# A graph-attention block: adjacency rows turned in pairs, x turned as f32, scores ahead of the seq products

## The diff under test

Adjacency rows are loaded in pairs (rows 2p and 2p+1 on one partition). VectorE joins them as f16 numbers, first row + 256 times the second, with the sum; ScalarE sums the first row alone. 16 turns and two copies as 16-bit numbers, both on ScalarE, write two bytes at once. x is normed four tiles ahead in rings of four; its ReLU is taken once, as f32, turned as f32, and split behind the turn by ScalarE (high) and VectorE (low). ScalarE, in place of VectorE, copies the seq products out. The scores of a tile go ahead of its seq products, which lag by up to five steps; four tiles of scores share a bank. The maximum of `W_seq` over partitions goes through a matmul in place of GpSimd's reduction. x comes in four loads, adjacency in eight, `W_seq` first; `W_out` comes after `s1row`; the flags of empty rows go through DRAM. The first head's values are made in two parts, 12 tiles and 4. Two smaller pieces lie in the main part: the values of a head are scaled by two instructions, and `layer2_scales` comes one head later.

```diff
+        SEQ_STEPS = [1, 2, 3, 5, 6, 8, 9, 11, 12, 14, 15, 16, 17, 18, 19, 20]
+        A_STEPS = SEQ_STEPS[-1] + 1
+        WA_STEP = 4
+        SCORE_STEPS = [max(u + 1, WA_STEP + 1) for u in range(NT)]
+        S1T_STEPS = [SCORE_STEPS[4 * c + 3] for c in range(NT // 4)]
+        PACK_STEPS = [3, 5, 7, 9, 11, 13, 15, 17]
+        PREP_STEP = SCORE_STEPS[-1]
+        MOST = 12
...
+            def x_load(c):
+                if c >= 2:
+                    sp.wait_ge(h_ready, 4 * c - 4)
+                sp.dma_start(xs[:, c % 2], x.rearrange("(c t p) n -> c p t n", p=P, t=4)[c]).then_inc(x_in[c % 2], 16)
+            def adj_load(t):
                 if t >= 2:
+                    sp.wait_ge(adj_packed, t - 1)
+                    sp.wait_ge(adj_deg, t - 1)
+                sp.dma_start(adjf[:, t % 2], adj.rearrange("(t p r) n -> t p r n", p=P, r=2)[t]).then_inc(adj_in[t % 2], 16)
...
+            x_load(1)
+            adj_load(0)
+            adj_load(1)
+            x_load(2)
+            adj_load(2)
+            x_load(3)
+            for t in range(3, NP):
+                adj_load(t)
...
-                pool.tensor_tensor(h16[:, t % 2, 1], hf[:, t % 2], h16[:, t % 2, 0], ALU.subtract).then_inc(hlow_ready, 1)
...
+            def degrees(t):
+                act.wait_ge(adj_in[t % 2], 16 * (t // 2 + 1))
+                act.activation(wqflat, adjf[:, t % 2, 0], ACT.Copy, accum_out=deg[:, t:t + 1]).then_inc(adj_deg, 1)
+            def high_halves(t):
...
+                act.activation(hT(t)[:, 0].rearrange("p c n -> p (c n)"), bank[t % 2][:], ACT.Copy).then_inc(hT_high, 1)
+            def keep_seq(u):
...
+                act.activation(seqh[:, u, :, 0:DH], heads_of(bank[2 + u % 2][:]), ACT.Copy, scale=pc("ws_back")).then_inc(seq_done, 1)
+            def keep_adjacency(t):
+                for half, (full, done) in enumerate(((adjp_lo, adjT_lo), (adjp_hi, adjT_hi))):
+                    act.wait_ge(full, t + 1)
+                    act.activation(adjT16[:, 8 * half:8 * half + 8, t * P:(t + 1) * P], bank16[5 + half], ACT.Copy, scale=MONE
+                                   ).then_inc(done, 1)
...
+            for s in range(A_STEPS):
+                for c in at_step(S1T_STEPS, s - 1):
+                    copy_s1T(c)
+                if s + 1 < NT:
+                    relu(s + 1)
+                for t in at_step(PACK_STEPS, s):
+                    degrees(t)
+                if s < NT:
+                    high_halves(s)
+                for u in at_step(SEQ_STEPS, s - 1):
+                    keep_seq(u)
+                for t in at_step(PACK_STEPS, s - 1):
+                    keep_adjacency(t)
+                if s == PREP_STEP + 1:
+                    exponentials()
+            first = list(act_tiles(0, 0))
+            value_high(0, slice(0, MOST), scaled_most, high_most)
+            act.wait_ge(s1row_in[0], 16)
+            act.wait_ge(negs_ready, 2)
+            mask(0, first[0])
+            keep_seq(NT - 1)
...
+            def low_halves(t):
+                dve.wait_ge(hT_high, t + 1)
+                dve.tensor_tensor(hT(t)[:, 1].rearrange("p c n -> p (c n)"), bank[t % 2][:],
+                                  hT(t)[:, 0].rearrange("p c n -> p (c n)"), ALU.subtract).then_inc(hT_ready, 1)
+            def pack(t):
+                dve.wait_ge(adj_in[t % 2], 16 * (t // 2 + 1))
                 if t >= 2:
+                    dve.wait_ge(adjp_hi, t - 1)
+                dve.scalar_tensor_tensor(packed[:, t % 2], adjf[:, t % 2, 1], PAIR, adjf[:, t % 2, 0], ALU.mult, ALU.add,
+                                         accum_out=dsum[:, t:t + 1]).then_inc(adj_packed, 1)
...
+            scale_weights()
+            statistics(0)
+            statistics(1)
+            weights_low()
+            for s in range(A_STEPS):
+                if s + 2 < NT:
+                    statistics(s + 2)
+                if s < NT:
+                    low_halves(s)
+                if s == WA_STEP - 2:
                     times_a1()
+                if s == WA_STEP - 1:
                     score_columns(0)
+                if s == WA_STEP:
                     score_columns(1)
                     split_score_columns()
+                for t in at_step(PACK_STEPS, s):
+                    pack(t)
+                for c in at_step(S1T_STEPS, s):
+                    keep_scores(c)
+                for t in at_step(PACK_STEPS, s):
+                    fix_empty(t)
+                if s == PREP_STEP:
+                    prepare()
+                if s == PREP_STEP + 2:
+                    scale_factors()
...
+            pe.matmul(bank[7][:, 0:P], pc("ws_part").to_broadcast([P, P]), identf[:], start=True, stop=True
+                      ).then_inc(ws_max_ready, 1)
+            for s in range(A_STEPS):
+                if s < NT:
+                    transpose_h(s)
+                for u in at_step(SCORE_STEPS, s):
+                    scores(u)
+                for t in at_step(PACK_STEPS, s - 1):
+                    transpose_adjacency(t)
+                for u in at_step(SEQ_STEPS, s):
+                    sequence(u)
+                for c in at_step(S1T_STEPS, s):
+                    transpose_scores(c)
```

More of the change, by code:

```diff
@@ L66, in gat_block_kernel @@
     QB = NT // NB
-    HB = 4
+    HB = 8
+    LB = 4
+    NP = NT // 2
+    PAIR = 256.0
+    MONE = float(MONE8)
     ACT_OF = [[3, 3, 3, 2], [3, 3, 3, 2]]
@@ L110, in gat_block_kernel @@
         gmaxes = sb("gmaxes", [P, H], F32)
-        deg = sb("deg", [P, NT], F32)
+        deg = sb("deg", [P, NP], F32)
+        dsum = sb("dsum", [P, NP], F32)
+        pairs = sb("pairs", [P, NP, 2], F32)
+        fixes = sb("fixes", [P, NP], F32)
         empty = sb("empty", [P, NT], F32)
@@ L114, in gat_block_kernel @@
         par = sb("par", [P, 40], F32)
[L115 to L120, removed]
+        lnst = sb("lnst", [P, LB, 6], F32)
+        lnmv = sb("lnmv", [P, LB, 2], F32)
+        lnve = sb("lnve", [P, LB], F32)
+        lnrs = sb("lnrs", [P, LB], F32)
+        lnrq = sb("lnrq", [P, LB], F32)
+        lnnm = sb("lnnm", [P, LB], F32)
         def carver(start):
@@ L234, in gat_block_kernel, with score_bank, at_step @@
         block = ctx.enter_context(nc.Block())
[L238 to L248, removed]
+        SEQ_STEPS = [1, 2, 3, 5, 6, 8, 9, 11, 12, 14, 15, 16, 17, 18, 19, 20]
[6 more added lines that the diff above has]
+        MOST = 12
+        def score_bank(c):
+            return bank[4 + 3 * (c % 2)]
+        def at_step(table, step):
+            return [i for i, st in enumerate(table) if st == step]
         C_STEPS = NT + 8
@@ L335, in norm_scalars, with times_a2 @@
                 pool.tensor_scalar(lnnm[:, b:b + 1], lnmv[:, b, 0:1], r[:, b:b + 1], -1.0, ALU.mult, ALU.mult).then_inc(nm, 1)
-            def value_products():
-                pool.wait_ge(wseq_scaled, 1)
+            def times_a2(c):
+                wv = wseq[:, :, 0:D].rearrange("p c (h d) -> p c h d", h=H)
+                pool.wait_ge(wseq_scaled, 2)
                 pool.wait_ge(arow_in, 32)
[L341 to L344, removed]
+                pool.tensor_tensor(prods[1][:, c], wv[:, c], arow[:, 1:2, :].to_broadcast([P, H, DH]), ALU.mult).then_inc(prod1, 1)
             links = [0]
@@ L376, in _, with value_low @@
             for t in range(NT):
[L377 to L388, removed]
-                pool.tensor_tensor(h16[:, t % 2, 1], hf[:, t % 2], h16[:, t % 2, 0], ALU.subtract).then_inc(hlow_ready, 1)
-                if t == 1:
-                    value_products()
+                if t >= LB:
+                    pool.wait_ge(h_ready, t - LB + 1)
+                norm_scalars(t, LB, H_SCALE, stats_ready, ve_done, rstd_done, None, nm_ready)
+                if 3 <= t < 3 + KC:
+                    times_a2(t - 3)
             pool.wait_ge(maxes_ready, 1)
             pool.partition_all_reduce(gmaxes[:], maxes[:], P, RMAX).then_inc(gmax_ready, 1)
[L397 to L401, removed]
+            def value_low(h, tiles, high, done):
+                pool.wait_ge(high, h + 1)
+                pool.tensor_tensor(values[:, h % 2, :, 1, tiles], vtmp[:, h % 2, :, tiles], values[:, h % 2, :, 0, tiles],
+                                   ALU.subtract).then_inc(done, 1)
+            value_low(0, slice(0, MOST), high_most, staged_most)
+            pool.wait_ge(staged_most, 1)
             for h in range(H):
-                value_low(h)
+                value_low(h, slice(0 if h else MOST, NT), high_ready, staged)
                 if h == 0:
@@ L438, in _ @@
                         pool.wait_ge(h2_ready, u - 1)
-                    norm_scalars(u, 1.0, cstats_ready, cve, crs, crq, cnm)
+                    norm_scalars(u, 2, 1.0, cstats_ready, cve, crs, crq, cnm)
         @block.scalar
         def _(act):
[L444 to L469, removed]
@@ L470, in _, with relu @@
-            act.wait_ge(prep_dve, 1)
-            act.activation(expab[:], expab[:], ACT.Exp).then_inc(prep_exp, 1)
```

(173 more changed lines are left out.)

230 lines of the change are left out of this document (89 added, 141 removed).

## The program it belongs to

```python
h = maximum(layernorm(x), 0)
seq = (h @ W_seq).reshape(N, 16, 32)
score1 = einsum('nhd,d->hn', seq, a1);  score2 = einsum('nhd,d->hn', seq, a2)
scores = leaky_relu(score1[:, :, None] + score2[:, None, :], 0.2) + (1 - adj) * -65500
hidden = einsum('hij,jhd->ihd', softmax(scores), seq).reshape(N, 512)
x = x + elu(hidden @ W_out + b_out)
h = maximum(layernorm(x), 0)
# then a layer with quantised h and weights (support_q), aggregated as adj @ support_q
x = x + ...
```

## The kernel as it stood

| | us |
|---|---|
| median of 3 runs (lowest to highest) | 676.82 (676.77 to 677.63) |
| the profiled execution's own time | 677.82 |
| its span in the profile | 676.0 |
| TensorE, matmuls busy | 574.8 (85%) |
| VectorE busy | 558.1 (83%) |
| ScalarE busy | 499.4 (74%) |
| GpSimd busy | 166.8 (25%) |

### Profiler output for the unedited kernel

How to read it: one execution, slowest core, us unless ns; L and a number is a source line. 1 busy time by engine, 2 the same in 40 slices (tenths; PEclk the granted TensorE clock), 3 DMA queues, 4 the chain that set the end, 5 groups by cost and what they waited for, 6 DMA issues and landing times.

```text
span 676.0 us, 21676 instructions
## 1 busy us (share of the span) xinstructions
PE 574.8 (85%) x9669; PEld 480.2 (71%) x9669; DVE 558.1 (83%) x674; ACT 499.4 (74%) x384; POOL 166.8 (25%) x195
## 2 busy tenths in 40 slices
PE   0469994595989899989899999899889889999998
PEld 0345662585989899989899999899889735444443
DVE  2799995489999998999998999989997459996322
ACT  3569983999999899689899799987780157886100
POOL 2545440401211220211221223220220145452000
PEclk9989998696999989999999999999999989999999
DMA  7467862011011011211011011011006000000222
GB/s 231 159 219 258 293 234 102 27 65 63 3 65 65 4 66 64 66 64 65 3 66 65 3 65 64 4 65 65 2 4 228 25 0 2 1 1 1 93 79 78
DMA packets 14528, 51.18 MB, mean 76 GB/s; under 512 B 2272, under 2 KB 2528, under 8 KB 10336
## 3 DMA queue, kind: packets, MB, share of 16 engines
q1 hardware_dynamic: 14432, 49.72, 20.6%
HBM read 45.39 MB, written 4.33 MB: 74 GB/s over the span
## 4 chain that ended last, share of the span: by engine, by line
DVE 44%; PE 25%; ACT 12%; issue 12%; DMA 3%; POOL 2%; SPq 1%; DVEq 0%; POOLq 0%; ACTq 0%
DVE region L735 12%; DVE region L743 10%; ACT region L512 10%; PE bank L966 8%; PE bank L949 8%; DVE sums L752 5%; PE bank L953 4%; PE bank L921 2%; DVE sums L765 2%; DVE vtmp L779 2%; DMA region<-in_x 2%; DVE vparts L856 1%; DVE region L824 1%; DVE lnst L826 1%; DVE region L836 1%
## 5 line engine op out<-in xcount | busy, mean ns | idle before, releaser
L949 PE MATMUL bank<-vparts,region 128*128 128x132 f16 x4096 | 372.5, 223 | 52.3 <-DVE sums L752 26.9
L949 PEld LDWEIGHTS bank<-vparts,region 128*128 128x128 fp8e4 x4096 | 368.3, 97 | 55.0 <-issue 55.0
L953 PE MATMUL bank<-vparts,adjT 128*128 128x66 f16 x4096 | 371.9, 194 | 0.0
L953 PEld LDWEIGHTS bank<-vparts,adjT 128*128 128x128 fp8e4 x4096 | 366.5, 98 | 0.0
L512 ACT ACTIVATE region<-s1row,sharps 128x2048 fp8e4<-128x2048 f32 x176 | 334.9, 1988 | 1.6 <-DMA s1row<-s_rows 1.6
L743 DVE TENSOR_TENSOR region<-region,adjT 128x2048 uint32<-128x2048 uint32 x64 | 147.5, 2305 | 13.8 <-ACT region L512 12.8
L400 POOL TENSOR_TENSOR vparts<-vtmp,vparts 128x1056 f16<-128x1056 f32 x16 | 63.4, 3965 | 280.0 <-ACT vparts L482 265.2
L735 DVE TENSOR_SCALAR region<-s1row,negs 128x2048 uint8<-128x2048 f32 x80 | 126.5, 1598 | 2.8 <-DMA s1row<-s_rows 2.8
L752 DVE TENSOR_REDUCE sums<-bank 128x132 f32<-128x264 f32 x128 | 49.1, 421 | 19.6 <-PE bank L953 19.6
L966 PE MATMUL bank<-region,adjT 128*128 128x512 f16 x256 | 56.1, 379 | 0.0
L1017 PE MATMUL bank<-wout,region 128*128 128x512 f16 x192 | 46.9, 396 | 0.0
(11 more groups left out here) (129 smaller groups left out, 564.0 us busy)
## 6 DMA issues: line engine op xcount, KB each, us to landing
region<-in_adj SPq DMA_DIRECT2D x16, 1024.0 KB, 5.1
s1row<-s_rows SPq DMA_DIRECT2D x16, 1024.0 KB, 4.7
region<-in_x SPq DMA_DIRECT2D x16, 256.0 KB, 3.2
region<-in_x SPq DMA_DIRECT2D x4, 1024.0 KB, 9.8
out_x<-s1row SPq DMA_DIRECT2D x16, 256.0 KB, 2.0
region<-in_L_gnn_W_seq SPq DMA_DIRECT2D x1, 1024.0 KB, 7.9
vparts<-in_L_gnn_W_out SPq DMA_DIRECT2D x1, 1024.0 KB, 8.7
vparts<-in_L_gnn_weight SPq DMA_DIRECT2D x1, 1024.0 KB, 5.5
```

Source lines behind the costliest of these rows:

```text
L949: pe.matmul(bank[b][:, q * HC:(q + 1) * HC], masks[:, j % SLOTS, key, tile], vparts[:, j % 2, key, :], start=key == 0 and q == 0, stop=Fal ...
L953: ins = pe.matmul(bank[b][:, q * HC + 2 * C:(q + 1) * HC], adjT8[:, key, tile], vparts[:, j % 2, key, 2 * C:HC], start=False, stop=key == ...
```

## Forecast, written ahead of the run

No single engine limits the front; the order of things does. First turn near 16 us, 17 steps to last scores near 92, then 10.4 us of products: first mask near 102; 676.8 - 15 = 662 us, range 651 to 671.

## On the chip

New time over old: 1.0103, so slower.

The changed kernel takes 685.11 us (median of 4 runs, 681.17 to 688.49) where the kernel before takes 676.8 us (675.12 to 677.63): a ratio of 1.0103, 95% interval 1.0067 to 1.0139. It is slower by 1%, some 8 us: little, but the interval lies wholly above 1. 15 us faster had been forecast. The profiled execution took 688.49 us with a span of 686.7 us, the longest of the four.

A forecast was written before the change was run, and what follows sets the result against it.

The forecast's parts named there:

- 15 us faster: Whole kernel: the first mask comes earlier, 676.8 - 15 = 662 us; chance of faster 0.87.
- the forecast of 102 us: End of the front part: the first mask starts near 102 us, where before it started at 117.62.
- 17 steps of 4.4 to 4.6 us: Front part, from the first turn of x near 16 us: these steps put the last scores near 92.
- 8.9 us on ScalarE: Front part: ScalarE's work per pair of tiles, 2.1 + 2.0 + 1.6 + 1.6 + 1.6 us, 4.4 a tile.
- the forecast had them near 92: Front part: the last scores come near 92 us, after 17 steps of 4.4 to 4.6 us.
- The first turn of x: Start of the front: without GpSimd's low half and reduction it comes near 16 us, about 9 us earlier.
- the two estimated copies: Front part: the high half and the seq copy, added on ScalarE, at 0.8 us each.
- the f32 turns: Front part, PE: turns in f32 cost more, while half of the adjacency turns are saved.
- a shift of the first mask reaches the end: From the first mask ScalarE's masks lead, so its shift should reach the end almost whole.
- 10.4 us had been allowed: Behind the last scores: four products left over, 10.4 us, hide trips that took 9.2 us after the last product.
- The other way it was to end slower: Front part: adjacency buffers and loads in lockstep, 85 us from 20, first mask at 122, 681 us; slower 0.09.

## Afterwards

### Why the prediction was wrong

**The main cause.** The change was to bring the first mask, from which the main part runs, 15 us earlier, and brought it 3.6 us later (121.2 us instead of 117.6), because two instructions stand in the wrong place in the program order of their engines. TensorE turned an adjacency pair ahead of seq products (those of a tile with `W_seq`) that were ready, and sat idle for about 3 us a pair until VectorE had packed it (joined its two rows) and fixed it (added one for rows with no neighbour). ScalarE summed the degrees of a pair, 2.0 us, ahead of the high half of a tile, which VectorE's program has ahead of the packing. With these two orders exchanged and nothing else changed, the kernel took 670.7 us instead of 685.1, and the first mask came at 106.5 us: 14.7 us earlier, for a gain of 14.4 us in the medians (2.05% by the ratios to the kernel before, 1.0103 and 0.9898, which is 13.9 us). TensorE's order alone gave 681.3 us, ScalarE's alone 676.8. Of the 19 us by which the first mask missed the forecast of 102 us, the two orders are thus 14.7, and the wait behind the scores, below, most of the rest.

**The step that failed** was the length of a step: "17 steps of 4.4 to 4.6 us", taken from the work of the busiest engine in a pair of tiles, 8.9 us on ScalarE. What set it was the ring of waits through the engines, longer than any engine's work: packing 2.3, fixing with its small instructions 1.3, turns 1.1, seq products 2.6, degree pass 2.0, high half, low half and the gaps between them, 11.5 us a pair as measured, 5.7 a step. ScalarE was busy for 6.9 us of these 11.5, TensorE for 7.6, VectorE for 6.0. That the packing, on an engine busy half of the time, was in the ring is shown by a run that packed only 128 of 2048 columns in six pairs: 2.0 us less for each, and the first mask 10.7 us earlier. With the two orders exchanged the pair took 8.4 us and the last scores were ready at 92.7 us, where the forecast had them near 92. That this comes so close is partly luck: ScalarE was busy for 6.8 of these 8.4 us, so its sum of 8.9 was too high (the high half took 0.59 us and the seq copy 0.69 where 0.8 each had been estimated, and only six tiles' seq products fell into four pairs), and TensorE was the busiest engine there, with 7.1. So the passes fitted into the forecast's time; that they would overlap was assumed and not read from the program.

The Trainium skill, "PSUM — Partial Sum Buffer", section "Engine vs sequencer instructions", says that the queues of ScalarE, VectorE and GpSimd are strictly first in, first out, and that TensorE's matmuls start in program order. The traces agree: seq products that were ready stood behind 13.9 us of waits ahead of the turns between 45 and 110 us, and 2.6 us when they went first, with both orders exchanged.

**TensorE's clock** made it worse. From 45 to 90 us the granted clock was 0.84 to 0.89 of 2.4 GHz on the mean, where the kernel before had 1.00. TensorE had sat idle for 3.0 us up to 60.1 us, and from 60 to 65 us it had 0.51, so nearly all at the lower level, 1.2 GHz (the window's columns are those of the windows above; then two pieces of the chain):

```profile
...
60.00:65.00 5.00, 4.89 (x24) 2.86 (x25) 2.44 (x7) 1.94 (x2) 2.02 (x6) 0.51 0.54 197
...
```

```profile
...
60.10 1.89 PE bank L1045 x16
61.99 4.09 PE bank L1024 x12
...
```

The 16 turns of a pair took 1.9 us there instead of 1.1, and the 12 seq products 4.1 instead of 2.6. At 95.25 us it was 1.9 and 3.6. By these rows the clock is worth an estimated 4 of the 46 us that four pairs took, 1 us of 11.5. With both orders exchanged the clock was 0.89 to 0.95 from 45 to 90 us. The Trainium skill, "TensorE: Matmul & The Clock Gate", section "HAM oscillation — how this bites in real kernels", describes such a swing between the two levels where waits fall between groups of products; the trace agrees in kind, with a wait for another engine in place of a wait for a load.

**What was right.** The first turn of x was forecast near 16 us and came at 14.8. Single passes cost what the rows had given, the two estimated copies somewhat less, and the f32 turns cost no more than the f16 ones had. Also right was that a shift of the first mask reaches the end, between kernels with the same main part: 14.7 us earlier there in one trace of each, 13.9 at the end by the ratios. With TensorE's order alone it was 3.0 and 4.9, with ScalarE's alone 8.3 and 7.6, with the short packing 10.7 and 9.8.

**What was missed behind the scores.** 10.4 us had been allowed from the last scores to the first mask, for the seq products of four tiles, which were to hide the two trips of the scores through DRAM. It was 14.9 us, and 13.7 with both orders exchanged: the turn of the last scores waits behind a pair's turns and a tile's products, and then ScalarE's first mask stands behind the copy of the 15th tile's products though its row has landed. In the change as made the row was there at 117.8 us, the mask started at 121.2.

**The other way it was to end slower** was that loads run in lockstep with their two buffers, for 681 us. The direction came out so, at 685, and not the reason: neither the packing nor the degree pass ever waited for a load.

**The rest of the 8 us** lies in the heads. Their first AND of masks with the adjacency came 4.1 us later than before and the last one 10.8 us, in the longest of the four runs; in the medians the end came 8.3 us later. Two scaling instructions for one cost 0.07 us a head, 1.1 us; put alone into the kernel before they measured 0.17% (-0.1 to 0.43%), 1.1 us, which the noise doesn't tell from nothing. The rest of what that run lost came where TensorE is late for an evacuation (VectorE reading a head's sums out of PSUM): VectorE sat idle 25.6 us ahead of these, against 19.6 before. Two windows of the kernel before, at the turn from head 4 to head 5 (length, busy us of PE, its weight loads, VectorE, ScalarE, GpSimd, then clock, DMA share, GB/s):

```profile
...
228.00:248.00 20.00, 16.63 (x341) 16.51 (x339) 19.83 (x21) 19.98 (x11) 1.57 (x1) 0.91 0.14 57
248.00:268.00 20.00, 19.37 (x440) 19.25 (x437) 17.25 (x16) 19.99 (x12) 4.22 (x1) 1.00 0.05 10
...
```

and the same place, which comes some 4.6 us later, in the profiled run of the changed kernel:

```profile
...
232.00:252.00 20.00, 16.48 (x313) 16.35 (x310) 19.83 (x22) 20.00 (x11) 2.19 (x1) 0.83 0.17 56
252.00:272.00 20.00, 20.00 (x458) 20.00 (x455) 15.05 (x15) 19.84 (x12) 4.21 (x1) 1.00 0.02 3
...
```

The clock fell to 0.83 instead of 0.91 over 20 us, 28 matmuls fewer are recorded, and VectorE, which sets the pace of the heads, was then idle 2.2 us longer. With the two orders exchanged the same place had 0.91 and no such loss, though its heads are written alike; and the kernel before itself varied between 674.5 and 682.2 us from run to run. Its mean granted clock was 0.972 and 0.962 in these two, but in another set of runs, at one and the same 0.967, it took anything from 675.7 to 681.5 us. So this part goes at least partly by the run; how much of it the change brings about each time stays open. The other piece of the change there, `layer2_scales` one head later, shows no cost: with both orders exchanged and one scaling instruction again, first AND to last took 390.3 us, against 391.0 before.

### What to carry to other kernels

When work is moved between engines that each keep their program order, the busiest engine's sum is only the lower bound of a step. Write down the ring (who waits for whom, through one step and into the next) and add its links; here the forecast's sum was 8.9 us a pair, the busiest engine had 7.6, and the ring took 11.5. Then look on each engine for an instruction that waits and has one behind it that could run: two such exchanges were worth 14 us here, more than the whole rewrite had lost.

### What the runs showed of the hardware

Four turns of 128x128 blocks of f32 took 0.45 us at full clock in the chain of waits, as long as the eight f16 turns of the kernel before, where the forecast had allowed them more. The fixing pass over 128x2048 f16 numbers took 0.75 us for most tiles of the kernel before, but 1.46 to 1.77 for four of the 16, and 0.75 for every pair once GpSimd's remainder pass (1.28 us a tile) was gone; that the two are connected was not tried. A copy out of PSUM to 16-bit integers took 1.02 us, as one to bytes had taken (1.01), with twice the bytes written.
